# Thought steps with centred second weights and parts taken by truncation, and attention's norm factors computed by VectorE

### What is the reference?

```python
# thought block
x_norm = layer_norm(x, in_gamma, in_beta)
thought = x_norm[:, -1, :] @ agg_w + agg_b
for _ in range(K_STEPS):                      # 4 steps, width 256 -> 1024 -> 256
    t = layer_norm(thought, pn_gamma, pn_beta)
    t = jax.nn.gelu(t @ d1_w + d1_b, approximate=False)
    thought = thought + (t @ d2_w + d2_b)
...
# attention, 16 query heads, 4 key heads, head width 128
def _rms_norm(x, w):
    v = jnp.mean(jnp.square(x.astype(jnp.float32)), axis=-1, keepdims=True)
    return (w * (x.astype(jnp.float32) * jax.lax.rsqrt(v + EPS))).astype(x.dtype)
```

### What was edited?

Thought block: the second weights are centred (each row's mean over the outputs is subtracted) beside the scan on ScalarE, so that the down product has no mean, and the means are summed over all four steps in PSUM and read once at the end. The residual column plus bias is put into the down product's PSUM by an identity product, in place of an addition by VectorE after it. Parts are taken by truncation: `upper` is a view of the upper 16 bits of an fp32 tile, for weights and for columns; ScalarE's rounding copies and its second gelu per step go. Attention: the three batches of factors are computed by VectorE, by a seed and three Newton steps, the first two with operands in PSUM; GpSimd's last query addition moves behind its two last key scalings.

```diff
+def rsqrt_seed(v, link, out, half):
+
+    magic = 0x5F3759DF - (1 << 22)
+    link(v.tensor_scalar(out.bitcast(I32), half.bitcast(I32), -0.5, float(magic), ALU.mult, ALU.add))
+
+
+def rsqrt_wide(v, link, out, half, tmp):
+
+    part, _ = tmp
+    rsqrt_seed(v, link, out, half)
+    for _ in range(NEWTON):
+        link(v.tensor_tensor(part, out, out, ALU.mult))
+        link(v.scalar_tensor_tensor(out=part, in0=part, scalar=-1.0, in1=half, op0=ALU.mult, op1=ALU.mult))
+        link(v.scalar_tensor_tensor(out=out, in0=part, scalar=1.5, in1=out, op0=ALU.add, op1=ALU.mult))
+
+
+def rsqrt_through_psum(v, link, out, half, part):
+
+    rsqrt_seed(v, link, out, half)
+    for _ in range(NEWTON):
+        link(v.scalar_tensor_tensor(out=part, in0=half, scalar=-1.0, in1=out, op0=ALU.mult, op1=ALU.mult))
+        link(v.tensor_tensor(part, part, out, ALU.mult))
+        link(v.scalar_tensor_tensor(out=out, in0=part, scalar=1.5, in1=out, op0=ALU.add, op1=ALU.mult))
...
+                    pool.wait_ge(centred, HO // PARTED * (q - PARTED + 1))
+                else:
+                    sh.thought_up.wait(pool)
+                pool.tensor_tensor(w.rest[:, piece], w.raw[:, piece], upper(w.raw[:, piece]), ALU.subtract).then_inc(rest_made, 1)
 
...
-                pool.wait_ge(second_made, q + 1)
-                pool.tensor_tensor(w.parts[2][:, piece], w.rest[:, piece], w.parts[1][:, piece], ALU.subtract).then_inc(third_made, 1)
+                pool.tensor_tensor(w.third[:, piece], w.rest[:, piece], upper(w.rest[:, piece]), ALU.subtract).then_inc(third_made, 1)
...
                 drive_by(pool, n).then_inc(drive_ready, 1)
-                if REST_FROM <= n < REST_FROM + 2 * PARTED:
+                if REST_FROM <= n < REST_FROM + PARTED:
                     take_first(n - REST_FROM)
                 elif THIRD_FROM <= n < THIRD_FROM + PARTED:
                     make_third(n - THIRD_FROM)
+                elif DOWN_FROM <= n:
+                    take_first(PARTED + n - DOWN_FROM)
...
-                if n == 0:
-                    sh.thought_up.wait(act)
                 if n == SUMS_FROM:
                     sh.thought_down.wait(act)
-                if n < 2 * PARTED:
-                    w, piece = piece_at(n)
-                    act.activation(w.parts[0][:, piece], w.rest[:, piece], ACT.Copy).then_inc(first_made, 1)
                 if SUMS_FROM <= n < SUMS_FROM + HO:
                     c = n - SUMS_FROM
-                    act.activation((acc, soft)[c // MC][:, c % MC, :], th.d2_w[:, c, :], ACT.Identity, accum_out=th.d2_mean[:, c:c + 1]).then_inc(sums_made, 1)
-                if SECOND_FROM <= n:
-                    w, piece = piece_at(n - SECOND_FROM)
-                    act.wait_ge(rest_made, n - SECOND_FROM + 1)
-                    act.activation(w.parts[1][:, piece], w.rest[:, piece], ACT.Copy).then_inc(second_made, 1)
+                    act.activation((acc, soft)[c // MC][:, c % MC, :], th.d2_w[:, c, :], ACT.Identity, accum_out=d2_sum[:, c:c + 1]).then_inc(sums_made, 1)
+                if MINUS_FROM <= n < MINUS_FROM + HO:
+                    c = n - MINUS_FROM
+                    act.wait_ge(sums_made, c + 1)
+                    act.activation(th.d2_minus[:, c:c + 1], d2_sum[:, c:c + 1], ACT.Copy, scale=-1.0 / DM).then_inc(minus_made, 1)
+                if CENTRE_FROM <= n < CENTRE_FROM + HO:
+                    c = n - CENTRE_FROM
+                    act.wait_ge(minus_made, c + 1)
+                    act.activation(th.d2_w[:, c, :], th.d2_w[:, c, :], ACT.Identity, bias=th.d2_minus[:, c:c + 1]).then_inc(centred, 1)
...
+def upper(t):
+
+    return t.bitcast(BF16)[..., 1::2]
...
-        tiles = [group.plain(f"{name}_part{i}", [P, k, n], BF16) for i in range(3)]
-        self.rest = flat(raw)
-        self.tiles, self.parts = tiles, [flat(t) for t in tiles]
+        rest, third = group.plain(f"{name}_rest", [P, k, n]), group.plain(f"{name}_third", [P, k, n], BF16)
+        self.raw, self.rest, self.third = flat(raw), flat(rest), flat(third)
+        self.tiles = [upper(raw[:, :, :]), upper(rest[:, :, :]), third]
...
-def column_product(pe, out, w, column, n_out, n_in):
+def column_product(pe, out, w, column, n_out, n_in, onto=False):
 
     for m in range(n_out):
         for k in range(n_in):
             for i, part in enumerate(w.tiles):
-                mm = pe.matmul(out[:, m, :], part[:, k, m * P:(m + 1) * P], column[:, k, :],
-                               start=k == 0 and i == 0, stop=k == n_in - 1 and i == 2)
+                mm = pe.matmul(out[:, m, :], part[:, k, m * P:(m + 1) * P], upper(column[:, k, :]),
+                               start=not onto and k == 0 and i == 0, stop=k == n_in - 1 and i == 2, skip_group_check=onto)
     return mm
...
-def split_column(v, link, full, parts, rest):
-
-    link.mark(v.tensor_tensor(rest, full, parts[:, :, 0], ALU.subtract))
-    link(v.tensor_tensor(parts[:, :, 1], full, parts[:, :, 0], ALU.subtract))
-    return v.tensor_tensor(parts[:, :, 2], rest, parts[:, :, 1], ALU.subtract)
+def split_column(v, link, column):
+
+    link(v.tensor_tensor(column[:, :, 1], column[:, :, 0], upper(column[:, :, 0:1])[:, :, 0], ALU.subtract))
+    return v.tensor_tensor(column[:, :, 2], column[:, :, 1], upper(column[:, :, 1:2])[:, :, 0], ALU.subtract)
...
                     came.wait_feat(pe)
                 beside(2 * i)
                 add_beta(i)
+                pe.wait_ge(biased_ready, i + 1)
+                pe.matmul(psum[:, DOWN, 0:3 * KC], sh.ident[:, :], biased_parts[:, :, :].rearrange("p k three -> p (k three)"),
+                          start=True, stop=False, skip_group_check=True)
+                pe.wait_ge(hid_ready, i + 1)
+                column_product(pe, triples(psum, DOWN, KC), a.d2, hid_parts, KC, HC, onto=True).then_inc(down_mm, 1)
                 pe.wait_ge(dot_ready, i + 1)
-                sums(step_mean, dot[:, :]).then_inc(means_mm, 1)
-                pe.wait_ge(hid_ready, i + 1)
-                column_product(pe, triples(psum, DOWN, KC), a.d2, hid_parts, KC, HC).then_inc(down_mm, 1)
+                mm = pe.matmul(step_mean, sh.ones[:, :], dot[:, i:i + 1], start=i == 0, stop=i == K_STEPS - 1, skip_group_check=True)
+                if i == K_STEPS - 1:
+                    mm.then_inc(means_mm, 1)
                 if 2 * i + 1 < NT * (KC + 1) + 1:
                     beside(2 * i + 1)
...
                 act.wait_ge(pre_ready, i + 1)
-                act.activation(hid[:, :], pre[:, :], ACT.Gelu).then_inc(gelu_done, 1)
-                act.activation(hid_parts[:, :, 0], pre[:, :], ACT.Gelu).then_inc(gelu_done, 1)
+                act.activation(hid, pre[:, :], ACT.Gelu).then_inc(gelu_done, 1)
...
             link.mark(v.tensor_scalar(mean[:, :], total, 1.0 / DM, None, ALU.mult))
-            link(minus_mean(cen[:, :], thought[:, :]))
+            link(minus_mean(cen, thought[:, :]))
             for i in range(K_STEPS):
                 squares()
-                link.mark(v.tensor_tensor(u[:, :], cen[:, :], vec("pn_g"), ALU.mult))
-                link(v.tensor_tensor(u_parts[:, :, 0], cen[:, :], vec("pn_g"), ALU.mult))
-                split_column(v, link, u[:, :], u_parts, u_rest[:, :]).then_inc(u_ready, 1)
-                link.mark(v.tensor_tensor(biased[:, :], cen[:, :], a.d2_bias[:, :], ALU.add))
+                link(v.tensor_tensor(u_parts[:, :, 0], cen, vec("pn_g"), ALU.mult))
+                split_column(v, link, u_parts).then_inc(u_ready, 1)
+                if i == 0:
+                    v.wait_ge(zeros_made, 1)
+                v.tensor_tensor(biased_parts[:, :, 0], cen, a.d2_bias[:, :], ALU.add).then_inc(biased_ready, 1)
                 link.mark(v.tensor_tensor(mean[:, :], mean[:, :], a.d2_bias_mean[:, :], ALU.add))
                 root = norm_factor(i + 4)
...
                 roots.wait(v, root)
                 v.scalar_tensor_tensor(out=pre[:, :], in0=pre[:, :], scalar=rs, in1=a.d1_bias[:, :],
                                        op0=ALU.mult, op1=ALU.add).then_inc(pre_ready, 1)
-                v.wait_ge(gelu_done, 2 * i + 2)
-                v.scalar_tensor_tensor(out=dots[:, :], in0=hid[:, :], scalar=1.0, in1=a.d2_mean[:, :],
-                                       op0=ALU.mult, op1=ALU.mult, accum_out=dot[:, :]).then_inc(dot_ready, 1)
-                split_column(v, link, hid[:, :], hid_parts, hid_rest[:, :]).then_inc(hid_ready, 1)
-                v.wait_ge(means_mm, i + 1)
-                link.mark(v.tensor_tensor(biased[:, :], biased[:, :], step_mean.broadcast_to([P, KC]), ALU.subtract))
-                link.mark(v.tensor_tensor(mean[:, :], mean[:, :], step_mean, ALU.add))
+                v.wait_ge(gelu_done, i + 1)
+                split_column(v, link, hid_parts).then_inc(hid_ready, 1)
+                v.scalar_tensor_tensor(out=dots[:, :], in0=hid, scalar=1.0, in1=a.d2_minus[:, :],
```

(93 more changed lines are left out.)

### What does the profiler show before the change?

The page is one execution under the profiler, slowest core; times in us unless marked ns, Lnnn a source line. Parts: engine busy times, 40 slices in busy tenths (PEclk is TensorE's granted clock), DMA queues, the critical chain, the costliest instruction groups (busy, mean ns, idle before and its releaser), DMA issues. The chain is left out here.

```text
span 418.9 us, 6654 instructions; the slowest of 8 cores (411.8 to 418.9 us)
## 1 busy us (share of the span) xinstructions
PE 360.3 (86%) x2298; PEld 279.0 (67%) x2298; DVE 264.2 (63%) x613; ACT 242.0 (58%) x548; POOL 192.2 (46%) x170
## 2 busy tenths in 40 slices
PE   7957877899899369686998989899999698999994
PEld 5642222398787248575887878788796397987673
DVE  1479999967454517998596788765355665432412
ACT  2698776503201056846659768877636487982321
POOL 0049999825301043694967767674215562000000
PEclk9887999999755559897899989999989989999998
DMA  6389800008900034511452842653009740000000
GB/s 138 153 208 246 267 0 1 0 10 243 339 37 3 0 94 149 137 53 50 117 126 85 205 87 91 132 113 84 1 2 311 215 96 2 0 2 2 0 0 13
DMA packets 27878, 39.91 MB, mean 95 GB/s; under 512 B 16076, under 2 KB 17900, under 8 KB 26733
## 3 DMA queue, kind: packets, MB, share of 16 engines
q1 hardware_dynamic: 27845, 39.49, 34.7%
HBM read 37.70 MB, written 0.21 MB: 90 GB/s over the span
## 5 line engine op out<-in xcount | busy, mean ns | idle before, releaser
L1888 DVE SCALAR_TENSOR_TENSOR s_acc<-psum,s_conv,s_acc 128x255 f32<-128x255 f32 (+2 forms) x96 | 38.8, 473 | 14.2 <-ACT s_acc L1702 13.9
L384 POOL TENSOR_TENSOR m_drive<-m_dtu,m_b_all 128x1024 f32<-128x1024 f32 x15 | 36.3, 2425 | 24.5 <-DVE m_dtu L639 24.5
L134 POOL TENSOR_TENSOR rstd<-rstd,root_power 128x2 f32<-128x2 f32 (+1 forms) x7 | 4.5, 641 | 87.3 <-DVE rstd L121 87.3
L512 PE MATMUL psum<-m_read,ident 128*128 128x512 f32 x64 | 33.3, 647 | 12.1 <-DVE m_read L663 12.1
L652 DVE TENSOR_TENSOR_SCAN m_state<-psum,m_drive 128x1024 f32<-128x1024 f32 x16 | 36.5, 2281 | 0.6 <-ACT psum L578 0.6
L1632 PE MATMUL psum<-s_ring_out,s_yg 128*128 128x256 f32 x128 | 33.8, 411 | 3.5 <-DVE s_yg L1943 3.5
L578 ACT ACTIVATE psum<-m_dt,m_a 128x255 f32<-128x255 f32 x64 | 26.6, 462 | 9.3 <-DVE m_state L652 9.3
L1632 PEld LDWEIGHTS psum<-s_ring_out,s_yg 128*128 128x128 f32 x128 | 25.3, 205 | 7.5 <-issue 4.1
L512 PEld LDWEIGHTS psum<-m_read,ident 128*128 128x128 f32 x64 | 11.4, 197 | 27.0 <-DVE m_read L663 18.2
L1702 ACT ACTIVATE s_acc<-psum,s_conv 128x256 f32<-128x256 f32 x32 | 16.2, 558 | 15.1 <-PE psum L142 9.1
L1839 POOL TENSOR_TENSOR s_sq_sum<-s_sq_sum,s_sq 128x512 f32<-128x512 f32 x15 | 20.8, 1388 | 7.7 <-ACT s_sq L1756 7.6
(11 more groups left out here) (377 smaller groups left out, 1059.1 us busy)
## 6 DMA issues: line engine op xcount, KB each, us to landing
s_ring_in<-in_s_w_in SPq DMA_DIRECT2D x32, 256.0 KB, 3.8
x_w_gu<-in_x_w_gu SPq DMA_DIRECT2D x1, 4224.0 KB
s_ring_out<-in_s_w_out SPq DMA_DIRECT2D x16, 256.0 KB, 4.2
x_w_dn<-in_x_w_dn SPq DMA_DIRECT2D x1, 2112.0 KB
f_d_w<-in_f_d_w SPq DMA_DIRECT2D x2, 1024.0 KB, 12.6
m_b_all<-m_bc_dram SPq DMA_DIRECT2D x4, 512.0 KB, 8.2
s_w_bc<-in_s_w_bc SPq DMA_DIRECT2D x1, 2048.0 KB, 10.6
a_w_q<-in_a_w_q SPq DMA_DIRECT2D x1, 2048.0 KB, 16.8
```

Source lines behind the costliest of these rows:

```text
L384: return eng.tensor_tensor(drive[:, n % SLOTS, :, :], dtu[:, :, :], b_all[:, n, :].unsqueeze(1).broadcast_to([P, MC, TOK]), ALU.mult)
L512: mm = pe.matmul(psum[:, Y + h, :], sh.ident[:, :], read[:, n % 2, part, :].rearrange("p m n -> p (m n)"), start=False, stop=n == MS - 1, ...
L1888: ins = v.scalar_tensor_tensor(out=dst[:, f, back:SEQ], in0=bank(b)[:, f, 0:SEQ - back], scalar=k.conv[:, row, SK - 1 - back:SK - back], i ...
```

### What were the times without the change?

| what | value |
|---|---|
| time, median of 3 runs | 418.23 us (416.04 to 418.67) |
| profiled execution, its own time | 420.61 us |
| span of its slowest core | 418.9 us (others from 411.8 us) |
| PE busy / DVE / ACT / POOL | 86% / 63% / 58% / 46% |
| Mamba scan loop | about 33 to 83 us |
| gelus of the four thought steps | start from 115.3 to 134.7 us |
| attention's factors asked for | 319.85 to 342.80 us |

### Did it help?

The kernel now needs 0.59% less time.

| | before | changed |
|---|---|---|
| time, median of 12 runs each | 417.37 us (416.01 to 418.67) | 414.44 us (413.62 to 417.39) |
| ratio, 95% interval | | 0.9941 (0.9924 to 0.9958) |
| spans of the cores in the profiled execution | 411.8 to 418.9 us | 410.2 to 412.6 us |

The account below looks back on a forecast made before the run. The prediction took VectorE to pace the scan, and TensorE the thought steps and what follows attention. From 418.23 us, +1.3 for the thought block and -2.5 for attention gave 417.0 us, range 413.4 to 420.0.

Parts of the forecast that it names:

- Attention, forecast 2.5 us: Attention: VectorE computing the factors in place of GpSimd's power shortens waits on the chain that ended last, -2.5 us.
- 0.7, 1.0 and 0.8: Attention: us saved in the first, second and third batch of factors, eleven instructions at 0.20 us replacing each GpSimd power.
- Thought block, forecast 1.3 us longer: Four thought steps: TensorE is the bound, so shorter VectorE work buys nothing and one more fp32 product costs, +1.3 us.
- 0.1 of slack: Thought step's end: two VectorE instructions become one, but only an estimated 0.1 us of slack on TensorE is gained.
- 0.3 for the last: Last thought step: it now waits for the mean at its end, +0.3 us.
- Strided weights, the rival for slower: Eight products with weights from every second half-word: doubled load time adds 7.5 us, giving 424.5 us; chance one in twelve.
- The scan, where the forecast counted nothing: Scan: ScalarE and GpSimd work moves about while VectorE sets the pace, so nothing is counted.
- The stages behind: What follows attention is paced by TensorE and keeps attention's gain; no term of its own in the sum.

### Why was the prediction right in its main terms and low in its sum?

**Main cause.** The measured gain is attention's. VectorE now computes the root factors of queries and keys itself and no longer waits for GpSimd's power. From attention's first rotation to its last maximum the median core took 60.8 us before and 58.05 us after. When only the factors were given back to GpSimd, the kernel took 416.89 us, ratio 0.9998 to the kernel before: the whole gain was gone. With this part alone in the kernel before it took 413.45 us, ratio 0.9898 (0.9869 to 0.9928); the whole change, in another series, had 0.9941 (0.9924 to 0.9958).

**Attention, forecast 2.5 us, measured 2.7 us: the mechanism right, the closeness of the number luck.** The forecast priced eleven dependent VectorE instructions at 0.20 us apiece, in place of three waits of about 3 us for GpSimd's power. In the trace they follow each other at 0.20 to 0.21 us, 2.2 us in all for 8 columns and 2.3 us for 16. GpSimd's power had taken 1.63 us for 8 columns and 2.90 us for 16, and for the first two batches it stood in a queue behind additions of 1.3 us. From VectorE's request to its use of the factors the three batches took 3.07, 3.40 and 3.16 us before and 2.24, 2.24 and 2.28 us after, so the gains are 0.8, 1.2 and 0.9 us, 2.9 us together, where the forecast had 0.7, 1.0 and 0.8. Two more terms, which the forecast did not have, nearly cancel.

The first is GpSimd's last query addition, which the change moved behind the key scalings. Before, the VectorE instruction of one column that stands ahead of the third request ran beside that addition; now it runs alone and is 0.6 us shorter. Kernel before (core 6), then changed kernel (core 2):

```profile
342.06 0.74 DVE L2321 TENSOR_TENSOR a_bias<-a_neg_max,a_q_scale 128x1 f32<-128x1 f32 x1
```

```profile
337.23 0.16 DVE L2371 TENSOR_TENSOR a_bias<-a_neg_max,a_q_scale 128x1 f32<-128x1 f32 x1
```

The second worked against the change. In the profiled execution of the changed kernel every core has a granted clock of 0.81 for 9 to 15 us, from 314 to 318 us on, and the stretch from first rotation to first maximum takes 19.0 us. In the kernel that differs from it only by one ScalarE copy in the scan's first iteration that level does not occur, and the same stretch takes 18.15 us. The changed kernel (core 2), then the one with the copy (core 0), busy time by windows (window, length, PE, PEld, DVE, ACT, POOL, PEclk, DMA, GB/s):

```profile
318.00:322.00 4.00, 4.00 (x20) 2.79 (x19) 3.68 (x17) 2.04 (x13) 3.47 (x3) 0.81 1.01 304
```

```profile
318.00:322.00 4.00, 4.00 (x25) 3.04 (x24) 3.62 (x17) 2.48 (x14) 3.20 (x4) 1.00 0.97 304
```

So 2.9 and 0.6 us were gained and about 0.85 us lost again. The loss was there in all twelve executions of the changed kernel, as far as their mean granted clock tells: averaged over the cores it was 0.907 to 0.911 in each, and 0.913 to 0.921 in every execution of the kernel with attention's part alone, of the one with attention given back, of the one without the identity product and of the one with the copy. The level of 0.81 occurs in none of the other seven profiled executions, not in that of the kernel before either. But those four kernels ran in a later series, perhaps on another chip, so it is open whether the kernel or the chip at that time made the difference. From the last maximum to the end it is 47.55 us before and after, so the later stages kept the gain.

**Thought block, forecast 1.3 us longer, measured 1.35 us: right in its reason, while two of its terms were off and cancelled.** The forecast said that TensorE bounds the steps at half clock, so that shorter VectorE chains buy nothing and one more fp32 product costs. The gelus' three intervals grew from 19.33 to 20.56 us on the median core. Adding one unused product of six columns per step to the kernel before did the same, 20.6 us. Taking the identity product out of the changed kernel gave 19.7 us; that kernel took 413.23 us against 414.44 us, but in another series, and a part of the difference is the clock in attention. The forecast had 0.32 us more for each of three steps (0.42 for the product, less 0.1 of slack) and 0.3 for the last, which waits for the mean. Measured were 0.41 us for each of the three intervals, so the slack was not there, and 0.1 us for the rest of the block.

**Strided weights, the rival for slower: did not come.** The 48 small products of a column now load two thirds of their weights from every second half-word of an fp32 tile. They start 26 to 27 ns apart, as with packed bf16 tiles. The Trainium skill, page "TensorE: Matmul & The Clock Gate", section "Weight-path perf modes — Fast Weight Load (FWL) and DoubleRow", says that the fast weight load reads its chunks packed or strided. By that rule the load costs the same, and the trace agrees.

**The scan, where the forecast counted nothing because VectorE sets the pace: wrong, a small term.** ScalarE had made the first bf16 part between the decays of the scan's first and second iteration, a copy of 0.62 us. It delayed the second scan instruction by 0.58 us. The change drops it; putting one such copy back brought the 0.58 us back. From first to last scan the cores with the shortest stretch differ by 0.5 us (48.7 and 49.25 us) and the medians by 0.3 us. What was missed is that in the first iteration VectorE waits for ScalarE's decays; it sets the pace only after that.

**The stages behind were taken as fixed: wrong, and the SSD stage is the largest missed term.** This stage, which the change does not touch, took 167.1 us before and 166.05 us after on the median core. Its granted clock dips from 1.00 to 0.50, mostly for 3 to 4 us at a time. In the kernel before one such dip lay at its end on six of eight cores, and five of these had another near 193 us; the changed kernel has neither. Windows on core 0, before and after:

```profile
298.00:302.00 4.00, 4.00 (x16) 3.26 (x16) 0.16 (x1) 0.00 (x0) 0.71 (x1) 0.60 0.02 4
```

```profile
298.00:302.00 4.00, 3.83 (x26) 3.62 (x27) 0.96 (x4) 0.12 (x1) 0.70 (x1) 1.00 0.01 4
```

All three kernels with the changed thought block have 166.05 to 166.1 us; the kernel before, the one with attention's part alone, and the changed one without the identity product have 167.1 to 167.3 us. So on the median core most of what the longer thought block cost came back in the next stage. That the length of the block does it is supported by two kernels that only lengthened the old one, by a product or by idle time: SSD fell to 166.1 us on the median core. But they got slower by 0.8% and 0.5%; a core over 3 us above the median, which was one in fifty before, was one in eight or nine there, and all of them had a low mean clock (0.899 or 0.903). What sets a dip was not shown. Nor do the times show the payback: the two kernels with VectorE's factors and without it took 413.45 and 413.23 us, the changed one 414.44 us, of which about 0.85 us are the clock of 0.81 in attention.

**The closing norm behind the scan grew by 0.35 us, not forecast and not explained.** On core 0 VectorE asks for the root at 87.56 us before and at 86.30 us after; GpSimd's power starts 0.33 us behind the request before and 0.69 us behind it after. It is so in all four kernels with the changed scan, and in none of the others. GpSimd, before and after:

```profile
87.89 0.72 POOL L134 TENSOR_TENSOR rstd<-rstd,root_power 128x2 f32<-128x2 f32 x1 [6.78 <-DVE rstd L121]
```

```profile
86.99 0.71 POOL L162 TENSOR_TENSOR rstd<-rstd,root_power 128x2 f32<-128x2 f32 x1 [9.36 <-DVE rstd L149]
```

**The sum.** Attention -2.7, thought block +1.35, norm +0.35, scan -0.3, SSD -1.05: -2.35 us, beside a measured -2.5 us. Of the core spans of all executions the median is 411.3 us for the changed kernel and 413.6 and 413.75 us for the kernel before in two later series, which fits. The forecast had -1.2 us with the last three terms at zero. It started from 418.23 us, the median of three executions, where twelve gave 417.37 us; that is 0.9 us of the 2.6 us between the 417.0 us forecast and the 414.44 us measured. Giving attention back leaves the other four terms, +0.35 us by this count, and the kernel measured 0.9998: within its interval.

### What carries over to other kernels?

When a latency-bound loop has independent work tucked beside it, look at the granted clock and at the other engine's busy time first: here TensorE at half clock filled the whole step, and moving an addition of 0.2 us from VectorE into a product of 0.42 us made the step longer. A tiny operation on another engine costs that engine's queue as well as itself: here eleven dependent VectorE instructions (2.2 us) beat one GpSimd power (1.63 us) behind an addition of 1.3 us. When a long GpSimd operation is moved, look at which tiny VectorE instructions ran beside it. And a stage that the change does not touch can still move by a microsecond, either way, when the dips of the clock fall elsewhere: read all cores, since the slowest one is the metric.

### What did the runs show of the hardware that was not expected?

- Dips of the granted clock from 1.00 to 0.50 in the SSD stage fall at other times on other cores of the same execution. A longer dip, of about 7 us near 193 to 201 us, and one of 3.4 us at 302 us make the difference between an SSD stage of 166.1 us and one of 169.9 us on two cores of one execution, where the kernel before had only seven dependent VectorE copies added behind its thought steps.
- A granted clock of 0.81, between 1.00 and 0.50, occurs on all eight cores of the changed kernel's profiled execution, for 9 to 15 us from 314 to 318 us on, and in none of the other seven. It made a stretch of 18.15 us about 0.85 us longer; what brings it on was not shown.
- While GpSimd works on SBUF, a tiny VectorE instruction with both inputs in SBUF ended with GpSimd's instruction. In the changed kernel, GpSimd's and VectorE's rows of the timeline, core 2:

```profile
327.81 1.28 POOL L2100 TENSOR_TENSOR a_k_rot<-a_k_rot,a_k_t 128x512 f32<-128x512 f32 x1 [3.93 <-DVE a_k_t L2315]
```

```profile
328.29 0.81 DVE L2371 TENSOR_TENSOR a_bias<-a_neg_max,a_q_scale 128x1 f32<-128x1 f32 x1
```

  GpSimd's ends at 329.09 and VectorE's at 329.10; without such company the same instruction takes 0.16 us. The Newton steps of the first two batches keep one operand in PSUM, and they ran at 0.17 us each while GpSimd added queries from 316.13 to 317.40 us. The Trainium skill, page "SBUF — State Buffer", section "Who interferes with whom", says that a VectorE instruction with two SBUF inputs contends with a GpSimd instruction that reads SBUF, and that one with at most one such input does not, as long as it is outside the perf modes that use two ports, which `tensor_scalar` can enter. The trace agrees on the instruction above and on the Newton steps. One SBUF input alone was not enough to be free of it: in the kernel before (core 6) the request of the second batch, a `tensor_scalar` from SBUF to SBUF, took 0.57 us and ended with GpSimd's addition, where the first request, with no such company, took 0.16 us. Which mode it ran in no row shows.

```profile
324.99 0.57 DVE L121 TENSOR_SCALAR a_rs<-a_ms 128x8 f32<-128x8 f32 x1
```

```profile
324.23 1.29 POOL L2054 TENSOR_TENSOR a_k_rot<-a_k_rot,a_k_t 128x512 f32<-128x512 f32 x1
```

  In the changed kernel the same step of the second batch writes to PSUM; it took 0.15 us at 320.28 us, while GpSimd added keys from 319.53 to 320.80 us. Whether the batches would be slower with all operands in SBUF was not tried.
